# Reordering the software-pipelined turn of a fused state-space and MLP layer

**Profiler page.** One profiled execution on the slowest core, in us unless ns is written; L12 is line 12 of the kernel. 1 busy time (PEld: TensorE's weight loads), 2 busy tenths in 40 slices (PEclk: granted clock), 3 DMA queues, 4 the chain that ended last, 5 costly groups with the idle time before them and its releaser, 6 DMA issues.

```text
span 446.5 us, 9983 instructions
## 1 busy us (share of the span) xinstructions
PE 358.8 (80%) x3962; PEld 246.1 (55%) x3962; DVE 281.2 (63%) x655; ACT 174.0 (39%) x305; POOL 139.1 (31%) x124
## 2 busy tenths in 40 slices
PE   0485299968997899978997799958997799867772
PEld 0352156754666556764666456744666466733662
DVE  2785686757766574837667584947666585857141
ACT  0215814562357214652346323652357324632010
POOL 1000166017601444017501544017601643054400
PEclk9998599987998599966999699986998699978597
DMA  7002001300031001300031001300031001200000
GB/s 187 2 1 71 24 0 37 86 1 23 1 96 26 2 23 46 79 1 23 1 86 34 9 16 52 73 1 23 1 95 25 25 0 44 56 25 0 1 1 28
DMA packets 19097, 14.86 MB, mean 33 GB/s; under 512 B 5045, under 2 KB 14826, under 8 KB 19050
## 3 DMA queue, kind: packets, MB, share of 16 engines
q1 hardware_dynamic: 16090, 13.67, 11.8%
q10 hardware_dynamic: 2960, 0.49, 0.6%
HBM read 3.67 MB, written 2.10 MB: 13 GB/s over the span
## 4 chain that ended last, share of the span: by engine, by line
issue 31%; PE 23%; DVE 20%; POOL 14%; ACT 9%; DMA 1%; SPq 1%; DVEq 0%; POOLq 0%; ACTq 0%
PE bank L1398 4%; POOL btmp L1132 4%; POOL btmp L1133 4%; PE bank L1296 4%; PE bank L1297 3%; PE bank L1248 3%; DVE h0l L723 2%; ACT xn L924 2%; POOL Uim L1135 2%; POOL Ure L1135 2%; DVE ec L608 2%; ACT gsq L1024 2%; ACT h0h L1010 2%; DMA tw<-in_theta_w 1%; POOL rstd L1104 1%
## 5 line engine op out<-in xcount | busy, mean ns | idle before, releaser
L1296 PE MATMUL bank<-h0h,W 128*128 128x512 f16 x128 | 57.0, 445 | 12.6 <-DVE h0l L723 12.6
L1104 POOL TENSOR_TENSOR rstd<-vare,minus_half 128x4 f32<-128x4 f32 x8 | 8.1, 1018 | 158.7 <-DVE negmean L501 158.7
L1297 PE MATMUL bank<-h0l,W 128*128 128x512 f16 x128 | 56.3, 439 | 0.0
L1248 PE MATMUL bank<-XW,xh 128*128 128x256 f16 x256 | 49.1, 280 | 0.0
L1110 POOL TENSOR_TENSOR rms<-msq,minus_half 128x4 f32<-128x4 f32 x8 | 14.7, 1839 | 83.6 <-DVE msq L719 83.6
L723 DVE SCALAR_TENSOR_TENSOR h1l<-bank,h1h 128x512 f16<-128x512 f32 x32 | 21.4, 688 | 26.7 <-ACT h1h L1010 26.4
L1406 PE MATMUL bank<-OW,gT 128*128 128x128 f32 x128 | 24.4, 368 | 17.0 <-DVE gT L715 17.0
L1010 ACT ACTIVATE h1h<-bank 128x512 f16<-128x512 f32 x32 | 18.2, 591 | 47.7 <-PE bank L1297 47.7
L658 DVE TENSOR_TENSOR GT<-bank,const 128x512 f32<-128x512 f32 x32 | 19.9, 683 | 26.6 <-PE bank L1325 26.6
L1248 PE MATMUL bank<-XW,xl 128*128 128x256 f16 x128 | 35.7, 279 | 0.0
L723 DVE SCALAR_TENSOR_TENSOR h0l<-bank,h0h 128x512 f16<-128x512 f32 x32 | 20.5, 682 | 23.3 <-ACT h0h L1010 23.3
(11 more groups left out here) (193 smaller groups left out, 941.3 us busy)
## 6 DMA issues: line engine op xcount, KB each, us to landing
xtok<-in_x SPq DMA_DIRECT2D x8, 256.0 KB, 2.8
cres<-bc SPq DMA_DIRECT2D x32, 64.0 KB, 2.1
cims<-bc SPq DMA_DIRECT2D x32, 64.0 KB, 2.3
bres<-bc SPq DMA_DIRECT2D x32, 64.0 KB, 2.1
bims<-bc SPq DMA_DIRECT2D x32, 64.0 KB, 2.5
out<-osb SPq DMA_DIRECT2D x8, 256.0 KB, 2.3
const<-constants SPq DMA_DIRECT2D x1, 576.0 KB, 5.6
KT<-in_in_proj_w SPq DMA_DIRECT2D x1, 320.0 KB
```

What stands on the lines that cost most here:

```text
L1248: last = M.matmul(dst, tok(x, c, k), w[:, k, :], start=False, stop=(k == TAPS - 1 and q == 2))
L1296: M.matmul(bank[4 + f % 2][:], w, h0h[:, k, :], start=(k == 0), stop=False)
L1297: last = M.matmul(bank[4 + f % 2][:], w, h0l[:, k, :], start=False, stop=(k == MT - 1))
```

**Old kernel.**

| what | value |
|---|---|
| time, median of 3 runs | 453.15 us (444.78 to 453.62) |
| the profiled execution: its own time, span | 449.35 us, 446.5 us |
| TensorE matmul busy | 358.8 us, 80% of the span |
| TensorE weight load busy | 246.1 us, 55% |
| VectorE busy | 281.2 us, 63% |
| ScalarE busy | 174.0 us, 39% |
| GpSimd busy | 139.1 us, 31% |
| mean granted TensorE clock, share of full | 0.872 |
| instructions | 9983 |

**Task.**

```python
xn = layernorm(x)                                  # over the 128 channels
# state-space branch, per sequence
zxbcdt = xn @ in_proj_w.T                          # z 256, x 256, B 64, C 64, dt 4
dt = softplus(zxbcdt[..., -4:] + dt_bias)
xBC = silu(causal_conv4(xBC) + conv_b)
theta = clip(theta_base + tanh(xn @ theta_w1) @ theta_w2, -pi/2, pi/2)
log_z = complex(-(lambda_base + viscosity_eta * theta**2) * dt, theta * dt)
# S_t = exp(log_z_t) * S_(t-1) + B_t * (x_t * dt_t);   y_t = real(C_t . S_t)
y = scan(log_z, B, C, x * dt) + D * x
g = y * silu(z)
g = g * rsqrt(mean(g * g) + eps) * norm_w
attn = g @ out_proj_w.T
# MLP branch, weights of +1 and -1
h0 = 2 * relu(s0 * concat(xn, -xn) @ W0)           # 512
h1 = 2 * relu(s1 * h0 @ W1)                        # 512
out = x + attn + s2 * h1 @ W2
```

**Patch.** VectorE: the layernorm of the next sequence moves from between the two gates to the head of the turn; the first gate moves ahead of the scan of the decay exponents; mean squares, the final sum and x times dt move to later places; the chain of dt of the next sequence is done at the end of the turn, not at the head of its own. ScalarE: the next x is normalised ahead of sine and cosine; the second exponential, the square and the check on it follow after the transposed x is written. GpSimd: the first half of B times K moves ahead of the reciprocal root of the mean square. TensorE: the next x is transposed ahead of the out products, and the second half of the first MLP layer stands ahead of the sums of squares.

```diff
--- before.py
+++ after.py
@@ -745,8 +745,12 @@
 
             def pipelined(n, p, pq, stored, has_back, has_front, next_loaded):
 
-                if has_front:
-                    dt_steps(n)
+                def first_gate(slot):
+                    if has_back:
+                        gated(n - 1, pq, 0)
+
+                if next_loaded is not None:
+                    layernorm(n + 1, 1 - p, next_loaded)
                 if has_back:
                     for h in EMPTIED:
                         g_base(n - 1, True, h)
@@ -756,38 +760,38 @@
                 if has_back:
                     states(n - 1)
                 if has_front:
-                    exponents(n, True)
-                if has_back:
-                    gated(n - 1, pq, 0)
-                if next_loaded is not None:
-                    layernorm(n + 1, 1 - p, next_loaded)
+                    exponents(n, True, first_gate)
+                else:
+                    first_gate(3)
                 if has_back:
                     gated(n - 1, pq, 1)
                 if has_front:
                     h0_low(n, 0)
                     h0_low(n, 1)
-                if has_back:
-                    mean_squares(n - 1)
-                if has_front:
-                    x_times_dt(n, p)
                     decayed(n, 0)
                     h0_low(n, 2)
                     h0_low(n, 3)
                 if next_loaded is not None:
                     xn_low(n + 1)
                 if has_back:
-                    final(n - 1, pq, stored)
-                if has_front:
+                    mean_squares(n - 1)
+                if has_front:
+                    decayed(n, 1)
                     h1_low(n, 0)
-                    decayed(n, 1)
+                    decayed(n, 2)
                     h1_low(n, 1)
-                    decayed(n, 2)
                     decayed(n, 3)
                 if next_loaded is not None:
                     dt_input(n + 1)
+                if has_back:
+                    final(n - 1, pq, stored)
                 if has_front:
                     h1_low(n, 2)
                     h1_low(n, 3)
+                    x_times_dt(n, p)
+                if next_loaded is not None:
+                    dt_steps(n + 1)
+                if has_front:
                     add_mlp(n, p)
                     largest(n)
 
@@ -849,6 +853,7 @@
             assert nd[0] == SETUP, nd
             v.wait_ge(set_dve, SETUP)
             dt_input(0)
+            dt_steps(0)
             pipelined(0, 0, 1, None, False, True, 16)
             with v.Fori(0, SEQS // 2 - 1) as i:
                 pipelined(2 * i + 1, 1, 0, 16 * i + 1, True, True, 16 * i + 32)
@@ -982,13 +987,16 @@
                 act.wait_ge(a_abs.sem, a_abs.done(n))
                 step(a_trig, A.activation(pcs, pabs[:], ACT.Sin, scale=-TURN, bias=halfpi[:, 0:1]))
 
-            def decays(n, fast):
-                if fast:
-                    act.wait_ge(s_ph.sem, s_ph.done(n))
-                    step(a_exp, A.activation(E[:], cum3[:, 0, :], ACT.Exp, scale=-1.0))
-                else:
-                    act.wait_ge(s_tail.sem, s_tail.done(n))
-                    step(a_exp, A.activation(E[:], diff[:], ACT.Exp))
+            def decays(n, fast, part=None):
+                if part != 1:
+                    if fast:
+                        act.wait_ge(s_ph.sem, s_ph.done(n))
+                        step(a_exp, A.activation(E[:], cum3[:, 0, :], ACT.Exp, scale=-1.0))
+                    else:
+                        act.wait_ge(s_tail.sem, s_tail.done(n))
+                        step(a_exp, A.activation(E[:], diff[:], ACT.Exp))
+                if part == 0:
+                    return
                 step(a_exp, A.activation(E2[:], cum3[:, 0, :], ACT.Exp))
                 if fast:
                     step(a_exp, A.activation(sq[:], cum3[:, 0, :], ACT.Square))
@@ -1036,11 +1044,11 @@
                     kt_copies(n - 1, True)
                 if has_front:
                     decay_rate(n)
-                    trig(n)
-                    decays(n, True)
                 if has_next:
                     normalised(n + 1, 1 - p)
                 if has_front:
+                    trig(n)
+                    decays(n, True, 0)
                     mlp_high(a_h0, t_h0, h0h, n, (0, 1))
                 if has_back:
                     squares(n - 1)
@@ -1049,6 +1057,7 @@
                 if has_next:
                     xn_t(n + 1)
                 if has_front:
+                    decays(n, True, 1)
                     mlp_high(a_h1, t_h1, h1h, n, (0, 1))
                 if has_next:
                     dt_exp(n + 1)
@@ -1135,31 +1144,34 @@
                     P.tensor_tensor(dst[:], btmp[0][:], btmp[1][:], op).then_inc(s_u.sem, 1)
                     g.wait_ge(s_u.sem, s_u.at(n, 3 * k + 3))
 
-            def b_and_k(n, ready):
+            def b_and_k(n, ready, part):
 
                 def subs(t):
                     return t[:].rearrange("p (c t) -> p c t", t=SUB)
 
                 br, bi = (view(x, 0, 128, SUB - 1, [[SUB, NSUB], [0, SUB]]) for x in (bres, bims))
-                g.wait_ge(b_in.sem, b_in.done(n))
-                g.wait_ge(ready.sem, ready.at(n, 2))
-                for k, (dst, (p1, f1), (p2, f2), op) in enumerate((
+                if part == 0:
+                    g.wait_ge(b_in.sem, b_in.done(n))
+                    g.wait_ge(ready.sem, ready.at(n, 2))
+                dst, (p1, f1), (p2, f2), op = (
                     (Bre, (Kre, br), (Kim, bi), ALU.add),
                     (Bim, (Kim, br), (Kre, bi), ALU.subtract),
-                )):
-                    P.tensor_tensor(subs(btmp[0]), subs(p1), f1, ALU.mult).then_inc(s_bk.sem, 1)
-                    P.tensor_tensor(subs(btmp[1]), subs(p2), f2, ALU.mult).then_inc(s_bk.sem, 1)
-                    g.wait_ge(s_bk.sem, s_bk.at(n, 3 * k + 2))
-                    P.tensor_tensor(dst[:], btmp[0][:], btmp[1][:], op).then_inc(s_bk.sem, 1)
-                    g.wait_ge(s_bk.sem, s_bk.at(n, 3 * k + 3))
+                )[part]
+                P.tensor_tensor(subs(btmp[0]), subs(p1), f1, ALU.mult).then_inc(s_bk.sem, 1)
+                P.tensor_tensor(subs(btmp[1]), subs(p2), f2, ALU.mult).then_inc(s_bk.sem, 1)
+                g.wait_ge(s_bk.sem, s_bk.at(n, 3 * part + 2))
+                P.tensor_tensor(dst[:], btmp[0][:], btmp[1][:], op).then_inc(s_bk.sem, 1)
+                g.wait_ge(s_bk.sem, s_bk.at(n, 3 * part + 3))
 
             def pipelined(n, has_back, has_front, has_next):
                 if has_next:
                     rstds(n + 1)
+                if has_front:
+                    b_and_k(n, s_kq, 0)
                 if has_back:
                     rms_of(n - 1)
                 if has_front:
-                    b_and_k(n, s_kq)
+                    b_and_k(n, s_kq, 1)
                     u_products(n)
 
             rstds(0)
@@ -1177,7 +1189,8 @@
                         n = SEQS + 2 * i + p
                         rstds(n)
                         b_times_c(n)
-                        b_and_k(n, s_kqg)
+                        for part in range(2):
+                            b_and_k(n, s_kqg, part)
                         rms_of(n)
                 g.nop()
             with nc.Else():
@@ -1213,7 +1226,8 @@
 
             def xn_transposed(n):
                 pe.wait_ge(a_xn.sem, a_xn.done(n))
-                wait_past(s_ph, n)
+                if not (isinstance(n, int) and n == 0):
+                    pe.wait_ge(s_ph.sem, s_ph.at(n - 1, PHASE_STEPS + 1))
                 for c in range(NCH):
                     last = M.transpose(bank[2][:, CH * c:CH * c + CH], xn[:, c, :], ident)
                 last.then_inc(t_T.sem, 1)
@@ -1448,14 +1462,15 @@
                         last.then_inc(t_y.sem, 1)
                 if has_front:
                     mlp0(n, (0, 1))
+                if has_next:
+                    xn_transposed(n + 1)
                 if has_back:
                     out_products(b)
+                if has_front:
+                    mlp0(n, (2, 3))
+                if has_back:
                     sums_of_squares(b)
                 if has_front:
-                    mlp0(n, (2, 3))
-                if has_front:
-                    if has_next:
-                        xn_transposed(n + 1)
                     mlp1(n, (0, 1))
                     if has_next:
                         dt_products(n + 1)
```

**Effect.** The edit saved 8.3% of the run time.

The changed kernel takes 410.54 us (median of 10 runs, 407.97 to 412.81) against 451.91 us for the kernel before in its 10 runs (444.78 to 456.07). The ratio is 0.917, with a 95% interval of 0.912 to 0.922: 41 us faster. The forecast was 423 us, between 409 and 438. A run more than 1.5% above the fastest of its kernel is left out of the ratios and intervals.

What follows compares the result with a forecast made beforehand. TensorE was taken to bound the steady turn (about 49.2 us). Savings of 4.9 us less about 0.6 us taken back gave 4.3 us in each of seven turns: 453.15 - 7 x 4.3 = 423 us, between 409 and 438 us.

Steps and rivals of the forecast that it cites:

- The sum of the hole: TensorE's stretch after the first half of the first MLP layer: four savings adding to 4.9 us a turn, in seven turns.
- an earlier gate: VectorE without layernorm between the gates: second gate ends near 242.1, so out products start some 1.3 us earlier.
- transposes hidden in the wait: TensorE: the four transposes fill the wait ahead of the out products, taking 1.06 us off the path.
- the wait for the squares: TensorE before summing the squares: squares are ready during the out products, saving 0.80 us a turn.
- the wait for the low halves: TensorE before the second MLP layer: summing squares after the MLP half covers the low halves, saving 1.75 us.
- upside: TensorE's granted clock: a shorter hole may also lift it; no time was counted for this.
- 0.6 us a turn back: Cost of the scan now waiting for the first gate and of queueing on ScalarE: about 0.6 us a turn.
- the dt chain and x times dt: VectorE, end of turn: 2.6 and 1.2 us share a 3.00 us idle, a little over what it holds.
- the rival of the prediction: dt work delays MLP addition, load, layernorm and G masks; some 2 us lost net a turn, 467 us; slower: 0.03.

**Why the prediction was right, and what it missed.**

**The main cause, as measured.** Call "the hole" the stretch of a turn from the start of the first half of the first MLP layer to the start of the second layer. In it TensorE also has the out products and the sums of squares to do, and it waits three times. In the kernel before it lasts 14.5 us a turn, in the changed kernel 6.9 us. Two things made it long. The layernorm of the next sequence stood between the two gates on VectorE, with its normalising on ScalarE and its transposes on TensorE inside the hole. And the low halves of the MLP came late: on ScalarE the second exponential and what follows it stood ahead of the high halves that they are made from, and on TensorE the second half of the first MLP layer stood behind the sums of squares. Moving layernorm alone (with the normalising and the transposes) cut the hole to 11.1 us and the time from 450.7 to 431.0 us. Adding the exponentials in two parts and the second MLP half ahead of the sums of squares cut it to 6.8 us and the time to 403.3 us. Putting layernorm back into the changed kernel lost 24 to 30 of its 41 us (434.0 and 440.25 us in two runs). That the hole is a matter of order and not only of the clock is shown by the run that filled TensorE's waits with unused matmuls: mean clock as in the changed kernel (0.937), yet 439.6 us and a hole of 14.6 us.

**The sum of the hole was right in kind and in size; the clock was left out.** The prediction added an earlier gate (1.3 us), transposes hidden in the wait (1.06), the wait for the squares (0.80) and the wait for the low halves (1.75): 4.9 us a turn. In the turn that it read the hole lasted 13.75 us; in a turn of the changed kernel it lasts 6.81 us. The four terms account for 4.8 of these 6.9 us: the out products start 1.2 us earlier with the transposes ahead of them, the transposes' 1.06 us are off the path, and both later waits are gone. The other 2.1 us are the clock, which the prediction named as upside and priced at nothing. The out products went from 3.67 to 2.05 us and the transposes from 1.06 to 0.60 us, with the same instructions. Behind the hole, the first half of the second layer went from 5.51 to 3.84 us, as the granted clock stayed full where it had lain between 0.62 and 0.70. In the mean of six turns the hole shrank by 7.65 us and the second layer with the x products by 1.34 us: 9.0 us where the sum had 4.9. The term that was mis-sized is the clock. The Trainium skill, in "TensorE: Matmul & The Clock Gate", section "Part 1: The HAM clock gate", says that the half rate is the array's default and that activity lifts it. The trace agrees that the clock fell behind an idle stretch (2.47 us); the run with the filled waits shows a fall with only 0.47 us of idling in the 6.7 us before it.

**What was taken back was priced too low, and in the wrong place.** The prediction took 0.6 us a turn back for the scan and ScalarE; measured are 3.0 us. The scan cost little: the stretch up to the end of y grew by 0.2 us. The cost came at the end of the turn. The prediction had said that the dt chain and x times dt (2.6 + 1.2 us) need only a little more than the 3.00 us of idle time there. They took 6.7 us (198.59 to 205.28): the twelve instructions of 128x16 of the chain alone took 5.3 us. Three of them were not short any more (L521 1.24 us and not 0.16), and each ends just behind a GpSimd product (L521 at 201.22 us, the product at 201.18); no run took these GpSimd products away. The MLP addition came late, TensorE waited 12.5 us for it in all, and the stretch from the MLP output to the next G products grew from 5.5 to 7.6 us a turn; the clock fell behind that wait in four of seven turns, so that the G products grew from 3.2 to 3.9 us. With the dt chain put behind the addition the kernel took 389.6 us, 3.0 us a turn less. So the rival of the prediction, dt work that delays the addition, the load and layernorm, did happen and cost 21 us; it did not turn the sign because the hole gave back more. The G masks of VectorE themselves still started as soon as TensorE was done with the G products, since both were late together.

**What it did not see.** The new order makes GpSimd's second half of B times K run beside VectorE's products of Q. VectorE's three instructions of 0.68 us took 1.22, 1.54 and 1.64 us; with that GpSimd work cut away the kernel took 389.5 us. It is not GpSimd's own new order that does it: in the kernel with layernorm's part, the exponentials and the MLP half alone (403.3 us), the second of the three takes 1.54 us too. The Trainium skill, in "SBUF — State Buffer", section "Who interferes with whom", says that a VectorE instruction with two SBUF inputs contends with a GpSimd instruction that reads SBUF. By that rule these three contend, and the trace agrees: the second of them, started at 233.43, ended 0.55 us after GpSimd's product ended at 234.42. The low halves of the MLP, with one input in PSUM, kept their duration beside GpSimd (1.27 us for two).

**The total, and the share of luck.** Forecast: seven turns of 4.3 us, 30 us. The two spans differ by 41.2 us: six full turns gave 36 us (49.6 to 43.6 us each), the eighth turn 3.0 us, and the first turn and what follows the last front 1.1 us each. 410.5 us lies in the range, near its low end, and luck has a share in that: a gain of 9.0 us a turn stood at 4.9, and a cost of 3.0 us stood at 0.6. With only the gain put right the sum would have been 453.15 - 7 x (9.0 - 0.6) = 394 us, with only the cost put right 453.15 - 7 x (4.9 - 3.0) = 440 us, both outside the range of 409 to 438 us. The mechanism of the hole was right on its merits.

**What stays open.** The moves of the final sum, of x times dt and of the first gate were not run one by one, nor were the order of the products of the decay exponents on VectorE and the new order on GpSimd. Together they separate the kernel with three parts (layernorm's, the exponentials, the MLP half: 403.3 us) from the changed kernel with its dt chain put behind the addition (389.6 us). TensorE's waits for the last low halves of the MLP (17.9 us against 3.5 us) point to the final sum and x times dt, but that is not shown. The exponentials and the MLP half were only run together, on top of layernorm's part. How much a clock that stays full would give in the old order is known only as 11 us or more.

**What to carry to other kernels.**

Read a hole in the bottleneck engine as a list of waits and of work that could fill it: here one small block between two gates, the transposes behind it, an exponential ahead of what was waited for and the order of two matmul groups were worth 47 us together (450.7 to 403.3 us). When the hole closes, add the instructions behind it at the full-clock durations that the same trace shows elsewhere. Fill an idle slot with durations measured beside the engines that will then run: 3.8 us of work took 6.7 us here. And look at what frees a buffer for a load: work put ahead of that instruction cost 21 us here.

**What the runs showed of the hardware.**

- Contention between VectorE and GpSimd is paid by both: VectorE's float32 products of two SBUF tensors went from 0.68 to 1.54 and 1.64 us, and GpSimd's product at the same time from 1.06 to 1.50 us. They take turns: each of the three VectorE instructions ended 0.55 us after a GpSimd instruction ended. Even a VectorE instruction on 128x16 elements took 1.24 us beside GpSimd's products where it took 0.16 us in a turn of the kernel before.
- The granted clock does not follow idling alone. In the run with filled waits TensorE idled 0.47 us in the 6.7 us up to 245.5 and the clock fell to 0.62 all the same, where the second MLP half and the transposes run; in the changed kernel the sums of squares and what follows them ran without a fall. Nor is one wait as good as another: behind a wait of 2.48 us the out products ran slow in five of six turns of the kernel before, and at full clock (2.05 us) in the sixth.
- The price of a fall: the same 16 out products 3.67 or 2.05 us, the same half of the second layer 5.51 or 3.84 us, the same G products 4.65 or 3.09 us.
